# Self attention with a zero-padded query stack, 128-row score products and smaller groups of value products

## The edit

The query stack gets 128 rows for each of the 16 heads, zero outside the head's own half. GpSimd clears it at the start of each self attention. The query copies out of PSUM go in two halves of 64 rows. Both score products run over 128 rows. The value products are issued with every group of four units (`PG = 1`), and the ring of probabilities has four groups instead of six.

```diff
--- before.py
+++ after.py
@@ -566,12 +566,12 @@
                     hT = sb("h_ts", [P, 2, DC, S], F32R, stack=st)
                     qk = sb("qk_t", [P, 2, 2 * DC, S], F32R, stack=st)
                     va = sb("v_ones", [P, NT, H, 32], stack=st)
-                    Qs = sb("q_stack", [P, H // 2, S], F32R, stack=st)
+                    Qs = sb("q_stack", [P, H, S], F32R, stack=st)
                     Ks = sb("k_stack", [P, H // 2, S], F32R, stack=st)
                     mx = sb("s_max_rows", [P, NT, H], stack=st)
                     m2 = sb("neg_max_rows", [4, HG, 2, S], F32R, stack=st)
-                    PG = 4
-                    pe_ring = 6
+                    PG = 1
+                    pe_ring = 4
                     pb = sb("s_probs", [P, pe_ring, 4, S], stack=st)
                     rec = sb("s_inv", [P, NT, H], stack=st)
                     on = x1
@@ -580,7 +580,7 @@
                     oS = hT
                     s, every = semaphores(st, "x1_stored stats inv hn_ready own hT_ps h32_ready hT_hi hT_lo qk_ps qk_hi qk_lo v_ps v_ready "
                                               "pile_ps q_piled k_piled late_piled s_ps s_max m_ps m_lo m_rows st_ps p_ready pv_done "
-                                              "oT_ready on_ps on_ready oS_ps oS_hi oS_lo x2_ps x2_ready h0_ready h0b stored batch_in")
+                                              "oT_ready q_zero on_ps on_ready oS_ps oS_hi oS_lo x2_ps x2_ready h0_ready h0b stored batch_in")
                     LAG = 30
                     UNITS = H * NT
                     OUT_AT = (UNITS + 3, UNITS + 5, UNITS + 22)
@@ -603,7 +603,7 @@
                                 sp.wait_ge(s["m_lo"], g + 1)
                                 for h in range(4):
                                     row = 64 * (h % 2) + 3 * DK
-                                    sp.dma_start(Qs[row:row + 2, (4 * g + h) // 2, :].bitcast(F32),
+                                    sp.dma_start(Qs[row:row + 2, 4 * g + h, :].bitcast(F32),
                                                  m2[h:h + 1, g, :, :].bitcast(F32))\
                                         .then_inc(s["m_rows"], 16)
                             for t in range(NT):
@@ -615,6 +615,8 @@
 
                         @block.gpsimd
                         def _(pool):
+                            for first in range(2):
+                                pool.memset(Qs[:, 8 * first:8 * first + 8, :].bitcast(F32), 0.0).then_inc(s["q_zero"], 1)
                             pool.memset(va[:, :, :, DK:32], 1.0)
                             inverse_root(pool, s["stats"], s["inv"], 2)
                             pool.wait_ge(s["h0_ready"], 1)
@@ -695,13 +697,11 @@
                             for i in range(UNITS + LAG + 8):
                                 if i < UNITS:
                                     h, qt = s_unit(i)
-                                    r = 64 * (h % 2)
                                     if i >= 3:
                                         pe.wait_ge(s["s_max"], i - 2)
                                     if i == UNITS // 2:
                                         pe.wait_ge(s["late_piled"], H // 2)
-                                    pe.matmul(bank(i % 3), Qs[r:r + 3 * DK, h // 2, qt * P:(qt + 1) * P],
-                                              Ks[r:r + 3 * DK, h // 2, :], start=True, stop=True).then_inc(s["s_ps"], 1)
+                                    pe.matmul(bank(i % 3), Qs[:, h, qt * P:(qt + 1) * P], Ks[:, h // 2, :], start=True, stop=True).then_inc(s["s_ps"], 1)
 
                                 if i in (0, 2):
                                     project(2 + i // 2, 3 + i // 2)
@@ -739,8 +738,7 @@
                                         pe.wait_ge(s["m_rows"], 64 * (g + 1))
                                     if j >= 3:
                                         pe.wait_ge(s["p_ready"], j - 2)
-                                    pe.matmul(bank(3 + j % 3), Ks[r:r + 3 * DK + 2, h // 2, kt * P:(kt + 1) * P],
-                                              Qs[r:r + 3 * DK + 2, h // 2, :], start=True, stop=True).then_inc(s["st_ps"], 1)
+                                    pe.matmul(bank(3 + j % 3), Ks[:, h // 2, kt * P:(kt + 1) * P], Qs[:, h, :], start=True, stop=True).then_inc(s["st_ps"], 1)
 
                                 u = (j - 6) // 4
                                 if j >= 6 and (j - 6) % 4 == 0 and u < UNITS // 4 and u % PG == PG - 1:
@@ -781,7 +779,9 @@
                                 if n % 2:
                                     ins = act.activation(Ks[:, n // 2, :], bank(b0), ACT.Identity, bias=ones_at[:, 0:1])
                                 else:
-                                    ins = act.activation(Qs[:, n // 2, :], bank(b0), ACT.Copy)
+                                    for half in range(2):
+                                        r = 64 * half
+                                        ins = act.activation(Qs[r:r + 64, n + half, :], PS[r:r + 64, b0, :], ACT.Copy)
                                 ins.then_inc(done, 1)
 
                             for n in range(2):
@@ -790,6 +790,7 @@
                                 keep_stack(n, 4 + n % 4, s["k_piled"])
                             for n in range(2, 4):
                                 round_qk(n, 1 + n)
+                            act.wait_ge(s["q_zero"], 2)
                             for n in range(H // 2):
                                 keep_stack(H // 2 + n, 3 + n % 2, s["late_piled"])
 
@@ -851,9 +852,13 @@
 
                             for n in range(2):
                                 qk_low(n, 2 + n)
+                            dve.wait_ge(s["q_zero"], 1)
                             for n in range(0, H // 2, 2):
                                 dve.wait_ge(s["pile_ps"], n + 1)
-                                dve.tensor_copy(Qs[:, n // 2, :], bank(4 + n % 4)).then_inc(s["q_piled"], 1)
+                                for half in range(2):
+                                    r = 64 * half
+                                    ins = dve.tensor_copy(Qs[r:r + 64, n + half, :], PS[r:r + 64, 4 + n % 4, :])
+                                ins.then_inc(s["q_piled"], 1)
                             for i in range(UNITS):
                                 h, qt = s_unit(i)
                                 dve.wait_ge(s["s_ps"], i + 1)
```

## The program it belongs to

```python
h = _layernorm(x, ln1_g, ln1_b)
qkv = h @ w_qkv + b_qkv
q, k, v = jnp.split(qkv, 3, axis=-1)
q = q.reshape(B, S, H, DK)      # S = 512, H = 16, DK = 16
k = k.reshape(B, S, H, DK)
v = v.reshape(B, S, H, DK)
scores = jnp.einsum('bqhd,bkhd->bhqk', q, k) / np.sqrt(DK)
attn = jax.nn.softmax(scores, axis=-1)
o = jnp.einsum('bhqk,bkhd->bqhd', attn, v).reshape(B, S, D)
x = x + o @ w_o + b_o
```

## The kernel as it stood

| what | value |
|---|---|
| median of 3 runs | 1291.77 us |
| profiled execution, its own time | 1292.41 us |
| its span | 1290.7 us |
| TensorE busy, share of the span | 990.9 us, 77% |
| VectorE busy | 707.4 us, 55% |
| ScalarE busy | 560.7 us, 43% |
| GpSimd busy | 159.8 us, 12% |
| mean granted TensorE clock | 0.815 |
| exponential of a unit (L809), 256 times | 609 ns each |
| maximum of a unit (L860), 256 times | 680 ns each, next one begins about 0.6 us after it |
| score product, 48 rows (L703), 256 times | 600 ns each |
| score product, 50 rows (L742), 256 times | 621 ns each |
| value product (L691), 512 records | 850 ns each |
| 24 products of 128 rows by 512 columns of the cross attention (L130, from 240.25 us) | 4.99 us together |

### Profiler output for the unedited kernel

How to read it: one execution, slowest core, us unless ns; L and a number is a source line. 1 busy time by engine, 2 the same in 40 slices (tenths; PEclk the granted TensorE clock), 3 DMA queues, 4 the chain that set the end, 5 groups by cost and what they waited for, 6 DMA issues and landing times. The chain is left out here.

```text
span 1290.7 us, 15597 instructions
## 1 busy us (share of the span) xinstructions
PE 990.9 (77%) x5353; PEld 735.1 (57%) x5353; DVE 707.4 (55%) x1472; ACT 560.7 (43%) x1132; POOL 159.8 (12%) x205
## 2 busy tenths in 40 slices
PE   3895997796999596889688699654359999999940
PEld 2684443685543485543477443253249889898830
DVE  4534851643761453583353584156338887878833
ACT  2232353332255232345322245230048888888820
POOL 3201000401000401000310100002700000000036
PEclk8897778797867898966798767755569999999975
DMA  5002000002000002000420000031536575665414
GB/s 163 1 1 84 1 2 17 16 0 83 1 1 1 33 0 83 0 1 1 146 74 1 16 2 2 32 116 49 195 115 232 183 239 200 210 224 187 163 62 150
DMA packets 80559, 99.59 MB, mean 77 GB/s; under 512 B 10538, under 2 KB 70134, under 8 KB 80502
## 3 DMA queue, kind: packets, MB, share of 16 engines
q1 hardware_dynamic: 73592, 90.07, 21.0%
q0 software_dynamic: 3072, 8.39, 2.0%
q10 hardware_dynamic: 3838, 0.42, 0.3%
HBM read 75.96 MB, written 22.54 MB: 76 GB/s over the span
## 5 line engine op out<-in xcount | busy, mean ns | idle before, releaser
L809 ACT ACTIVATE s_probs<-banks 128x512 f32<-128x512 f32 x256 | 137.2, 609 | 129.6 <-PE banks L742 129.0
L860 DVE TENSOR_REDUCE s_max_rows<-banks 128x1 f32<-128x512 f32 x256 | 161.9, 680 | 50.4 <-PE banks L703 48.9
L130 PE MATMUL banks<-sorted_x_t,w_s 128*128 128x256 f32 x1104 | 162.8, 284 | 2.5 <-DVE sorted_x_t L1324 2.5
L130 PEld LDWEIGHTS banks<-sorted_x_t,w_s 128*128 128x128 f32 x1104 | 145.6, 191 | 10.1 <-DVE sorted_x_t L1324 2.9
L1261 PE MATMUL banks<-w_s,hid_s 128*128 128x512 f32 x368 | 142.2, 408 | 8.7 <-DVE hid_s L1340 8.5
L703 PE MATMUL banks<-k_stack,q_stack 48*128 48x512 f32 x256 | 126.7, 600 | 17.5 <-DVE s_max_rows L860 13.0
L742 PE MATMUL banks<-q_stack,k_stack 50*128 50x512 f32 x256 | 119.1, 621 | 4.6 <-ACT s_probs L809 4.2
L1340 DVE TENSOR_TENSOR hid_s<-hid,hid_s 128x256 fp32r<-128x256 f32 x184 | 77.9, 423 | 59.6 <-ACT hid_s L1308 59.6
L1263 PE MATMUL banks<-w_s,hid_s 128*128 128x256 f32 x368 | 103.2, 281 | 0.0
L703 PEld LDWEIGHTS banks<-k_stack,q_stack 48*128 48x128 f32 x256 | 57.9, 240 | 75.8 <-DVE s_max_rows L860 46.9
L1303 ACT ACTIVATE hid<-banks,b_now 128x256 f32<-128x256 f32 x184 | 85.1, 463 | 23.6 <-PE banks L130 23.6
(11 more groups left out here) (186 smaller groups left out, 1418.5 us busy)
## 6 DMA issues: line engine op xcount, KB each, us to landing
w_raw<-in_L_ffn_W_dram SPq DMA_DIRECT2D x46, 1024.0 KB, 6.9
ctx<-in_ctx_dram SPq DMA_DIRECT2D x4, 1536.0 KB
sorted_in<-zeros SPq DMA_DIRECT2D x1, 5888.0 KB, 20.1
sorted_x<-sorted_in SPq DMA_DIRECT2D x23, 256.0 KB, 3.5
sorted_out<-sorted_y SPq DMA_DIRECT2D x23, 256.0 KB, 3.3
x_tokens<-in_x_dram SPq DMA_DIRECT2D x4, 512.0 KB
x_residual<-in_x_dram SPq DMA_DIRECT2D x4, 512.0 KB, 3.4
x_rows<-x SPq DMA_DIRECT2D x4, 512.0 KB, 3.4
```

The lines of the kernel that those rows point to most:

```text
L130: ins = pe.matmul(out_ap, lhsT(a, k), rhs(b, k), start=first and n == 0, stop=last and n == 3 * k_chunks - 1)
L809: act.activation(pb[:, u % pe_ring, j % 4, :], bank(3 + j % 3), ACT.Exp, scale=SSCALE)\
L860: dve.tensor_reduce(mx[:, qt, h:h + 1], bank(i % 3), AX, ALU.max).then_inc(s["s_max"], 1)
```

## Expected

All hangs on TensorE's clock: 14 to 15 us saved a batch, 2 to 3 more in the first 30 iterations, against 6 for memsets and 1 for split copies; net about 11, 44 in all: 1246 us, range 1218 to 1272.

## Measured

The edit saved 3.3% of the run time.

The changed kernel takes 1250.05 us (median of 3 runs, 1244.43 to 1250.42) against 1291.77 us: a ratio of 0.9665, interval 0.9619 to 0.9712. The profiled execution has a span of 1242.5 us, 48.2 us less than before, and a mean granted clock of 0.873 instead of 0.815. Later, on one chip with its own runs of the kernel before (median 1295.17 us), it took 1248.90 us, ratio 0.9644 (0.9628 to 0.9660).

A forecast was written before the change was run, and what follows sets the result against it.

The forecast's parts named there:

- the mechanism of the clock: Self attention's score products: full-row products raise TensorE's clock to mostly 2.4 GHz; if not, kernel near 1360 us.
- the changes of array shape: First 30 iterations: losing the switches between 48-row and 128-row products saves 2 to 3 us a batch.
- the value burst as the cost: Paired part: each burst costs 6.00 us with VectorE and ScalarE idle, four about 22 us a batch; the change spreads them.
- The stretch: Paired iterations at 0.77 us, 30 more at 0.63: 47 us instead of 65; with clock dips 14 to 15 saved.
- The padding: Self attention's head: memsets ahead of the inverse root cost 6 us a batch, split query copies about 1 us.
- the cross attention: Stage outside the self attention, assumed untouched by the change, like the experts.

## Review

### Why the prediction was right

The forecast was 1246 us (1218 to 1272), the measured time 1250 us. The direction, the size and the mechanism of the clock held; one cause was credited with far too much. That the number came within 4 us is partly luck: the forecast was 11 us a batch, all from the self attention, 44 us in four. Its own terms (14 to 15, and 2 to 3, less 7) come to 9 to 11. By the traces the self attention gave 9.5 a batch, 38.1 us in four; about 8 us came from the cross attentions of batches two to four and 1.7 from the time ahead of the first self attention, which it had left untouched.

In what follows, the head of a self attention runs from its first instruction to its first score product, the first 30 iterations from there to the first product with keys on the rows, and the stretch from there to the last transposition of the outputs.

**Main cause: full rows keep TensorE at 2.4 GHz.** The prediction said that all hangs on the clock and that full-row products would keep it up. With the full rows alone (value products still in bursts of 16, no padding, so that each product sums two heads) the kernel took 1223.06 us beside 1295.17, 72 us less; in its stretches the granted clock was 0.96 to 0.99 instead of 0.67 to 0.68, and they took 52.9 us instead of 65.2. With the spread value groups alone it took 1302.94 us beside 1295.10, and its clock there was 0.64 in two batches and 0.82 in two. TensorE had been busy for 61.9 of the stretch's 65.9 us before, so a full engine did not keep the clock up. In the run with spread groups alone it was busy for 47.75 of 48.23 us at a clock of 0.50, and right behind that for 15.36 of 18.82 us at 1.00. The Trainium skill, page "TensorE: Matmul & The Clock Gate", section "Part 1: The HAM clock gate", has the gate follow how busy the engine was; by that alone the clock would have stayed up here, so by these traces the busy share alone does not decide it. The full rows also end the alternation between row halves and most changes of shape; which of the three the clock answers to was not tried.

**Second gain, the changes of array shape.** The prediction gave 2 to 3 us a batch to the first 30 iterations, for the switches between 48-row and 128-row products. Full rows without padding brought 4.3 us (27.5 to 23.2), with the clock at 0.92 before and 0.95 after: before, an iteration with one score product and two stack products took 1.08 us, with full rows 0.69 to 0.81. Of that the changed kernel gives 1.6 us back. ScalarE copies each query stack in two halves there (0.59 us each), and TensorE waits for them, 1.1 us a batch; the prediction had left that out, so its net of 2 to 3 us, met at 2.7, came from two terms of which one was too small and the other missing. The Trainium skill, "TensorEngine Tiling (Array Packing)", section "Key Properties", says that a change of the tiling mode drains the engine; the traces agree, in that a 128-row product follows a 48-row one 0.42 us later and a full-row one 0.23.

**The step that failed: the value burst as the cost.** The prediction said that what costs is the burst of 16 value products, 22 us a batch in four bursts with VectorE and ScalarE idle. The idle time was real, but about half of it was the clock's: with full rows the same burst takes 3.64 us instead of 6.00 and VectorE waits 3.03 instead of 5.87. The other half is mostly work that has to be done in either order. Spreading the groups on top of full rows took only 3 us off the kernel (1223.06 to 1219.95), 2.0 us a batch off the stretches, since the iterations with both score products and value groups among them are held by TensorE at 0.76 us each, where VectorE alone would allow 0.61.

**The stretch: right size.** The prediction had 47 us with the clock always up and, with dips, 14 to 15 us saved a batch; 13.7 us were measured in the mean of four batches (65.2 to 51.5). Dips are not what lies between 47 and 51.5, for the clock was 0.97. Iterations with both score products took 0.76 us in their steady part (0.77 forecast) and the 30 behind them 0.65 (0.63 forecast). What the forecast left out are the transpositions of maxima and outputs, the copies of the value sums, for which TensorE waits 0.4 to 0.6 us each, and the first three microseconds at the lower level; how much each makes was not tried.

**The padding: right.** The prediction took 6 us a batch for the memsets ahead of the inverse root and 1 us for the split copies ahead of the first score. Measured: 5.6 us (the inverse root starts 7.85 us behind GpSimd's first instruction instead of 2.22) and, of the 7.27 us that the head became longer in the second batch, the other 1.6. The same kernel without padding, memsets and split copies took 1219.95 us beside the changed kernel's 1248.90: these cost 29 us of the 75 that the other parts bring.

**Not foreseen: the cross attention.** The prediction left it untouched. It became 2 to 3 us a batch shorter, in one group of products that in the second batch took 7.56 us at a clock of 0.60 before and 4.72 at 1.00 after. The same code takes 74.2 to 77.3 us in the traces of these kernels, 74.2 to 77.2 within one execution of the full rows alone. Why a dip falls in one place and not in another was not tried.

### What to carry to other kernels

Where products use less than the full array, read the granted clock of that stretch beside TensorE's busy share before an idle wait is blamed: part of a burst or a wait there may be the slow clock. Making and copying the zeros cost 29 us here, against a kernel that leaves them out and so gives wrong scores; that is the most that a cheaper way to the same zeros could win. A large memset on GpSimd has a price that depends on what VectorE does beside it: ahead of the inverse root it delayed VectorE by 5.6 us a batch, and moved behind it it held up the normalization instead, by 6.6 us. A place where VectorE needs neither was not tried.

### What the runs showed of the hardware

- At the upper clock, 48-row products on alternating row halves are faster than full-row ones (2.70 to 2.85 us against 3.05 for four iterations with two score products each and one value group). They lose by the clock that goes with them: at the lower level the same four took 4.49 us.
- A stretch with 48-row products and spread value groups has two courses in one execution: 57.0 us at a mean clock of 0.82 and 67.0 us at 0.64, and the kernel's ten runs lie between 1279.84 and 1317.40 us. In the changed kernel the stretches of an execution's four batches agree within 0.1 us.
- A VectorE `tensor_scalar` between SBUF tensors waits for a GpSimd memset that began before it: one of 0.40 us alone took 7.02 us beside two memsets of 3.51 us. In the changed kernel even one of 4 elements takes 1.64 us instead of 0.17, ending with the first memset, while the statistics on VectorE beside it take 1.41 us as ever. The Trainium skill, "SBUF — State Buffer", section "Who interferes with whom", describes such an exclusive lock on a shared pair of ports, held for the whole instruction. The traces agree; as to two memsets in a row, they show both courses: in all four batches of the changed kernel the VectorE instruction got through after the first, and with the memsets moved it waited for both in all four.
